# Two attention layers and their feed-forwards: experts read a transposed output product, raw rows enter attention 2, values weighed in fp16 halves

**Trace summary.** One profiled execution on the slowest core, in us unless ns is written; L12 is line 12 of the kernel. 1 busy time (PEld: TensorE's weight loads), 2 busy tenths in 40 slices (PEclk: granted clock), 3 DMA queues, 4 the chain that ended last, 5 costly groups with the idle time before them and its releaser, 6 DMA issues.

```text
span 90.7 us, 1488 instructions; the slowest of 8 cores (86.0 to 90.7 us)
## 1 busy us (share of the span) xinstructions
PE 78.1 (86%) x509; PEld 51.1 (56%) x509; DVE 52.8 (58%) x157; ACT 44.7 (49%) x105; POOL 30.0 (33%) x45
## 2 busy tenths in 40 slices
PE   5999999999997665759997839999997899799970
PEld 2428556875987222345675515499994356344640
DVE  0315553660459998999968063002426879898880
ACT  4010167986959699998541793440502052110600
POOL 0070200000199299518056891000001669700000
PEclk9999999999999999999999995555699999999999
DMA  0989998998960000000000000000000000000003
GB/s 12 167 293 334 318 307 277 427 244 293 361 228 11 11 4 0 0 0 0 0 0 0 0 0 0 7 0 0 0 0 0 0 4 0 0 7 0 0 9 111
DMA packets 2762, 7.76 MB, mean 86 GB/s; under 512 B 698, under 2 KB 1474, under 8 KB 2114
## 3 DMA queue, kind: packets, MB, share of 16 engines
q1 hardware_dynamic: 2610, 7.57, 26.7%
q10 hardware_dynamic: 144, 0.09, 0.3%
HBM read 7.40 MB, written 0.26 MB: 85 GB/s over the span
## 4 chain that ended last, share of the span: by engine, by line
PE 63%; DVE 20%; ACT 9%; issue 3%; POOL 1%; DVEq 0%; POOLq 0%; ACTq 0%
PE bank L468 12%; PE bank L578 12%; PE bank L453 8%; PE bank L557 5%; PE bank L406 4%; PE bank L393 3%; PE bank L437 3%; PE bank L421 2%; DVE e_acc L1093 2%; DVE f_hm L1017 2%; DVE e_xn L1052 2%; DVE f_hid L994 2%; PE bank L571 1%; ACT L697 1%; ACT L757 1%
## 5 line engine op out<-in xcount | busy, mean ns | idle before, releaser
L578 PE MATMUL bank<-warm 128*64 128x512 bf16 x43 | 15.6, 470 | 0.9 <-DVE minus_half L1102 0.9
L468 PEld LDWEIGHTS bank<-v_blocks,a0t_probsT 128*128 128x128 f32 x80 | 11.3, 226 | 0.8 <-issue 0.7
L468 PE MATMUL bank<-v_blocks,a0t_probsT 128*128 128x51 f32 x80 | 11.7, 311 | 0.0
L1238 POOL TENSOR_SCALAR w_r<-w,w_inv 128x512 f32<-128x512 f32 x8 | 5.5, 705 | 14.2 <-DVE w_deq L954 14.2
L1230 POOL TENSOR_TENSOR ew_low<-ew,ew_high 128x512 f16<-128x512 f32 x8 | 9.1, 1158 | 0.3
L578 PEld LDWEIGHTS bank<-warm 128*64 128x64 bf16 x43 | 4.7, 126 | 7.5 <-issue 5.4
L453 PE MATMUL bank<-first,a0t_probs 128*128 128x128 f32 x40 | 7.2, 331 | 1.6 <-ACT a0t_probs L697 1.5
L453 PEld LDWEIGHTS bank<-first,a0t_probs 128*128 128x128 f32 x40 | 5.7, 173 | 2.8 <-issue 2.7
L1093 DVE SCALAR_TENSOR_TENSOR e_acc<-bank,e_mix_w,e_acc 128x256 f32<-128x256 f32 x14 | 6.5, 479 | 0.9
L1211 POOL TENSOR_TENSOR e_rstd<-e_var_eps,minus_half 128x1 f32<-128x1 f32 x2 | 1.1, 554 | 16.8 <-DVE e_var_eps L1048 16.8
L926 DVE COPY a0t_probsT<-bank 128x512 f32<-128x512 f32 x4 | 2.8, 691 | 6.3 <-PE bank L453 6.3
(11 more groups left out here) (180 smaller groups left out, 163.2 us busy)
## 6 DMA issues: line engine op xcount, KB each, us to landing
w<-w SPq DMA_DIRECT2D x2, 1024.0 KB, 10.0
ew<-experts SPq DMA_DIRECT2D x2, 1024.0 KB, 17.0
layer_sb<-layer SPq DMA_DIRECT2D x1, 1024.0 KB, 12.0
b_sb<-b SPq DMA_DIRECT2D x1, 512.0 KB
first<-pack_a SPq DMA_DIRECT2D x1, 333.0 KB, 4.7
x_in<-x SPq DMA_DIRECT2D x2, 128.0 KB, 4.2
wq_sb<-wq SPq DMA_DIRECT2D x1, 256.0 KB, 5.5
wv_sb<-wv SPq DMA_DIRECT2D x1, 256.0 KB, 5.7
```

The costliest lines, as they stand in the source:

```text
L468: mm = pe.matmul(a.bank(3)[:, h * VW:(h + VH) * VW], a.probsT[:, c, :], v_blocks[a.layer][:, c, :, :].rearrange("p h w -> p (h w)"), start ...
L578: pe.matmul(bank[0:64, :], warm[:, :], warm[:, :].unsqueeze(1).to_broadcast([P, HALF // 64, 64]), start=True, stop=True)
L1238: G.tensor_scalar(piece(w12_r, n, i), piece(w12, n, i), w_inv[:, n:n + 1], MAGIC, ALU.mult, ALU.add).then_inc(s_round[n], 1)
```

**Starting point.**

- times of three runs, slowest core: 93.01, 93.34, 97.73 us; median 93.34 us
- span of the profiled execution, slowest core (core 0): 90.7 us; its own device time isn't listed apart from the three above
- spans of the other cores: 86.0 to 88.0 us
- mean granted TensorE clock, core 0; the others: 0.944; 0.961 to 0.980 of full
- busy share of core 0: TensorE matmul, VectorE, ScalarE, GpSimd: 86%, 58%, 49%, 33%
- the chain that ended last, share of the span: TensorE 63%, VectorE 20%, ScalarE 9%, issue 3%

**Computes.**

```python
x = x + tanh(g_xattn[0]) * L0_xattn(layernorm(x), ctx, ctx, ...)  # softmax(q k^T * 16**-0.5) v Wo, 16 heads of 16, 77 keys
x = x + tanh(g_ffn[0]) * L0_ffn(layernorm(x), w1, b1, w2, b2)
x = x + tanh(g_xattn[1]) * L1_xattn(layernorm(x), ctx, ...)       # scale 1 / 16**-0.5
x = x + tanh(g_ffn[1]) * L1_ffn(layernorm(x), router_w, router_b, expert_w, expert_b)

def L0_ffn(x, w1, b1, w2, b2):                                    # 256 -> 1024 -> 256
    h = bitlinear(x, w1, b1); h = gelu(h); return bitlinear(h, w2, b2)
def bitlinear(x, w, b):                                           # int8-like rows, ternary weights
    return act_quant(rmsnorm(x)) @ weight_quant(w).T + b
def L1_ffn(x, router_w, router_b, expert_w, expert_b):            # top 1 of 8 experts
    probs = softmax(x @ router_w.T + router_b); top1 = argmax(probs)
    return (x @ expert_w[top1].T + expert_b[top1]) * max(probs)
```

**Patch.**

- Weighing the values (both layers): probabilities and values are each split into an fp16 high and low part. One weighing is 30 fp16 products (high by high, high by low, low by high for 10 chunks) in place of 10 fp32 ones. ScalarE copies all three chunks of turned probabilities as the high part; VectorE subtracts them to make the low part. VectorE writes the value blocks of both layers.
- Attention 2: the query takes the raw rows, turned as soon as they are there; the query weights have their mean over the input rows taken off (`query_means`, `centre_queries`), which does the centring.
- Feed-forward: the first bias is a one-row matmul into the product's banks ahead of the product, with the bias times the reciprocal of the scale that is undone; the Gelu reads PSUM with that scale. VectorE's pass over the hidden rows is gone.
- Experts: their input is made transposed and centred in PSUM, as the centring blocks times the turned rows plus centred, gated output weights times the turned heads. The row's 1/deviation goes into the expert's weight. The router takes fp16 halves too; the chosen expert's bias is gathered by a 0/1 matrix.
- The orders of all engines are new, with 39 `keep_warm` matmuls in place of 43.

```diff
@@ TensorE: values and weighing
-    mm = pe.matmul(a.bank(3)[:, h * VW:(h + VH) * VW], a.probsT[:, c, :],
-                   v_blocks[a.layer][:, c, :, :].rearrange("p h w -> p (h w)"), start=(c == 0), stop=(c == PC - 1), ...)
+    def product(c, p, v):
+        h = FIRST_HEAD[c]
+        return pe.matmul(a.bank(3)[:, h * VW:(h + VH) * VW], a.probsT[p][:, c, :],
+                         v_blocks[a.layer][v][:, c, :, :].rearrange("p h w -> p (h w)"),
+                         start=(c == 0 and p == 0 and v == 0), stop=(c == PC - 1 and p == 1), skip_group_check=True)
+    # with_high(b): waits for s_probsT_high, product(c, 0, 0) and product(c, 0, 1) of up to 4 chunks
+    # with_low(b): waits for s_probsT_low, product(c, 1, 0)
+    with_high(0); with_high(1); with_low(0); with_high(2); with_low(1)
+    with_low(2).then_inc(a.s_heads_psum, 1)
@@ VectorE
+def probs_low(a, b):
+    dve.wait_ge(a.s_probsT_high, a.nth(b + 1, 3))
+    V.tensor_tensor(a.probsT[1][...], a.bank(b)[:, 0:n * P], a.probsT[0][...], ALU.subtract).then_inc(a.s_probsT_low, 1)
+def centre_queries(src):
+    dve.wait_ge(s_wq_mean_psum, 1)
+    V.scalar_tensor_tensor(wq[1], src..., -1.0 / D, wq[1], ALU.mult, ALU.add).then_inc(s_wq_centred, 1)
@@ feed-forward
-    V.scalar_tensor_tensor(f.hid[:, at], f.banks[1 + half][:, :], f.undo[:, 0:1], b1_sb[:, at], ALU.mult, ALU.add)
-    nc.scalar.activation(f.hid[:, at], f.hid[:, at], ACT.Gelu).then_inc(f.s_gel, 1)
+    V.reciprocal(f.undo[:, 1:2], f.undo[:, 0:1]).then_inc(f.s_undo, 1)
+    pe.transpose(f.banks[2][0:2 * STRIPE, 0:P], f.undo[:, 1:2].to_broadcast([P, 2 * STRIPE]), ident)
+    copy(f.undo_row[:, :], f.banks[2][0:2 * STRIPE, 0:P])
+    for half in range(2):
+        pe.matmul(f.banks[1 + half][:, :], f.undo_row[row, :], b1_sb[row, :], start=True, stop=False, ...)
+    nc.scalar.activation(f.hid[:, at], f.banks[1 + half][:, :], ACT.Gelu, scale=f.undo[:, 0:1]).then_inc(f.s_gel, 1)
@@ experts
-    V.tensor_scalar(e.xn[:, :], A1[e.t].x_out[:, :], e.mean_var[:, 0:1], e.rstd[:, 0:1], ALU.subtract, ALU.mult)
-    turn(e.xn, e.banks[0], e.s_xT_psum)
+def centre_turned(a):          # 4 fp32 matmuls 128x128: centring[:, int(k != o), :] by a.xT[:, k, :], into a.bank(2)
+def out_turned(a, e):          # 4 fp32 matmuls 128x128: wo_centred[:, k, o * P:(o + 1) * P] by a.headsT[:, k, :], onto them
+    copy(e.xT_high..., A1[e.t].bank(2)[:, 0:D]).then_inc(e.s_high, 1)
@@ TensorE's order, attention 2 and experts
-max_turn(A1[1]); keep_warm(2); subtract_max(A1[1]); weigh(A1[0]); probs_turn(A1[1]); heads_turn(A1[0])
-weigh(A1[1]); attn_out(A1[0]); keep_warm(1); heads_turn(A1[1]); attn_out(A1[1]); keep_warm(3)
-expert_turn(EX[0]); keep_warm(3); router(EX[0]); expert_pair(EX[0], 0); expert_turn(EX[1])
-expert_pair(EX[0], 1); router(EX[1]); mix_turn(EX[0]); expert_pair(EX[1], 0); ...
+max_turn(A1[1]); weigh(A1[0]); centre_turned(A1[0]); heads_turn(A1[0]); subtract_max(A1[1]); attn_out(A1[0])
+out_turned(A1[0], EX[0]); probs_turn(A1[1]); router(EX[0]); expert_pair(EX[0], 0); weigh(A1[1]); mix_turn(EX[0])
+centre_turned(A1[1]); heads_turn(A1[1]); bias(EX[0]); attn_out(A1[1]); out_turned(A1[1], EX[1])
+expert_pair(EX[0], 1); router(EX[1]); expert_pair(EX[1], 0); ...
```

More of the change, by code:

```diff
@@ L75, in __init__ @@
         self.probs = before.probs if before else sb(n + "probs", [P, PC * P])
-        self.probsT = before.probsT if before else sb(n + "probsT", [P, PC, P])
+        self.probsT = before.probsT if before else [sb(n + f"probsT{i}", [P, PC, P], F16) for i in range(2)]
         self.den_inv = sb(n + "den_inv", [P, H])
@@ L268, in flamingo_kernel @@
         k_blocks = [sb(f"k_blocks{n}", [P, C, SH, KEYS]) for n in range(2)]
-        v_blocks = [sb(f"v_blocks{n}", [P, PC, VH, VW]) for n in range(2)]
+        v_blocks = [[sb(f"v_blocks{n}_{i}", [P, PC, VH, VW], F16) for i in range(2)] for n in range(2)]
         abs_sum = sb("abs_sum", [P, 2, 4])
@@ L275, in flamingo_kernel @@
         w2t = w12_t[:, 1, :].rearrange("p (f d) -> p f d", f=FC)
+        rw_parts = sb("rw_parts", [P, 2, C, E], F16)
+        eb_parts = sb("eb_parts", [E, 2, D], F16)
+        wo_sum, wo_mean = (sb(n, [P, C]) for n in ("wo_sum", "wo_mean"))
+        wo_centred = sb("wo_centred", [P, C, D])
+        centring = sb("centring", [P, 2, P])
         ew_high = sb("ew_high", [P, C, E, D], F16)
@@ L312, in flamingo_kernel @@
         s_gate_b2 = sem("gate_b2_ready")
+        s_centring = sem("centring_blocks_ready")
+        s_wo_steps = sem("out_weight_mean_steps")
+        s_wo_centred = sem("out_weights_centred")
+        s_small_high = sem("router_and_bias_high")
+        s_small_low = sem("router_and_bias_low")
+        s_wq_mean_psum = sem("query_means_psum")
+        s_wq_centred = sem("query_weights_centred")
         s_ew_scaled = sem("experts_scaled")
@@ L372, in values @@
             def values(n, dst):
+                if n:
+                    pe.wait_ge(s_wq_centred, 1)
                 pe.wait_ge((s_wv0, s_layer1)[n], 16)
@@ L382, in value_rows @@
                 pe.wait_ge(s_v_low, n + 1)
[L383 to L389, removed]
+                for half in range(2):
+                    for c in range(PC):
+                        at = P * c % KEYS
+                        h = FIRST_HEAD[c]
+                        mm = pe.matmul(dst[half][:, c * VH * HD:(c + 1) * VH * HD], pick[:, at:at + P],
+                                       v_parts[:, half, h * HD:(h + VH) * HD], start=True, stop=True)
+                    mm.then_inc(s_v_psum, 1)
             def turn(src, dst, done):
@@ L396, in query_turn, with query_means @@
             def query_turn(a):
-                pe.wait_ge(a.s_stats, a.nth(3, 4))
-                turn(a.centred, a.banks[0], a.s_xT_psum)
+                if a.layer:
+                    pe.wait_ge(FF[a.t].s_x_out, 1)
+                    turn(a.x_in, a.banks[0], a.s_xT_psum)
+                else:
+                    pe.wait_ge(a.s_stats, 3)
+                    turn(a.centred, a.banks[0], a.s_xT_psum)
+            def query_means(dst):
+                pe.wait_ge(s_layer1, 16)
+                pe.wait_ge(s_fixed, 3)
+                for k in range(C):
+                    mm = pe.matmul(dst, ones[:, :], wq[1][:, k, :], start=(k == 0), stop=(k == C - 1))
+                mm.then_inc(s_wq_mean_psum, 1)
             def query(a):
-                pe.wait_ge((s_wq0, s_layer1)[a.layer], 16)
+                if a.layer:
+                    pe.wait_ge(s_wq_centred, 1)
+                else:
+                    pe.wait_ge(s_wq0, 16)
                 pe.wait_ge(a.s_xT, a.nth(1))
@@ L414, in scores @@
                 if a.layer == 0 and a.t == 1:
-                    pe.wait_ge(s_v[0], 1)
-                if a.layer == 1 and a.t == 0:
-                    pe.wait_ge(s_copy1, 2)
+                    pe.wait_ge(s_v[0], 2)
+                if a.layer == 1:
+                    pe.wait_ge(s_v[1], 2)
                 for o in range(C):
@@ L454, in probs_turn, with weigh, with_high, with_low @@
                     mm.then_inc(a.s_probsT_psum, 1)
[L456 to L466, removed]
-                    h = FIRST_HEAD[c]
-                    mm = pe.matmul(a.bank(3)[:, h * VW:(h + VH) * VW], a.probsT[:, c, :],
[L469 to L472, removed]
+            def weigh(a):
+                pe.wait_ge(s_v[a.layer], 2)
+                pe.wait_ge(s_v_ones, 4)
+                def product(c, p, v):
+                    h = FIRST_HEAD[c]
+                    return pe.matmul(a.bank(3)[:, h * VW:(h + VH) * VW], a.probsT[p][:, c, :],
+                                     v_blocks[a.layer][v][:, c, :, :].rearrange("p h w -> p (h w)"),
+                                     start=(c == 0 and p == 0 and v == 0), stop=(c == PC - 1 and p == 1), skip_group_check=True)
+                def with_high(b):
+                    pe.wait_ge(a.s_probsT_high, a.nth(b + 1, 3))
+                    for c in range(4 * b, min(4 * b + 4, PC)):
+                        product(c, 0, 0)
+                        product(c, 0, 1)
+                def with_low(b):
+                    pe.wait_ge(a.s_probsT_low, a.nth(b + 1, 3))
+                    for c in range(4 * b, min(4 * b + 4, PC)):
+                        mm = product(c, 1, 0)
+                    return mm
+                with_high(0)
+                with_high(1)
+                with_low(0)
+                with_high(2)
+                with_low(1)
+                with_low(2).then_inc(a.s_heads_psum, 1)
             def heads_turn(a):
@@ L494, in ff_turn, with undo_turn, hidden_bias @@
                 turn(f.xm, f.banks[0], f.s_xmT_psum)
+            def undo_turn(f):
+                pe.wait_ge(f.s_undo, 2)
+                pe.transpose(f.banks[2][0:2 * STRIPE, 0:P], f.undo[:, 1:2].to_broadcast([P, 2 * STRIPE]), ident).then_inc(f.s_undo_psum, 1)
+            def hidden_bias(f):
+                pe.wait_ge(f.s_undo_row, 1)
+                pe.wait_ge(s_b1, 32)
+                for half in range(2):
```

(140 more changed lines are left out.)

373 lines of the change are left out of this document (190 added, 183 removed).

**Forecast.** No single engine was taken to bound the kernel: TensorE leads attentions and experts, VectorE the feed-forward. The sum was 93.3 - 4.5 - 1 - 2 = 85.8 us, between 82.0 and 90.0.

**After the run.** Change in run time: -10.5%.

The changed kernel takes 83.59 us (median of four runs, 82.48 to 84.70) against 93.18 us before (four runs, 92.72 to 97.73): a ratio of 0.895, 95% interval 0.884 to 0.905. The forecast was 85.8 us. Two of the changed kernel's runs, near 84.7 us, were slow, with one core's mean clock at 0.938, and the ratio is that of fast runs.

What follows compares the result with a forecast made beforehand.

Steps and rivals of the forecast that it cites:

- The weighing, counted at 4.5 us: Both attentions: fp16 products shrink the weighings; about 1 us for each of two in attention 1, 2.5 us for the slow one.
- The feed-forward, counted at 1 us: Feed-forward: VectorE loses four hidden passes of about 0.7 us, two on the path; reciprocal, turned scale and bias matmul come back.
- The experts, counted at 2 us: Experts: first tile stops waiting for the second's weighing, statistics, normalisation and turning; output multiplied twice; TensorE gains filler; 2 us.
- Raw rows against value blocks, counted as even: Attention 2: queries no longer wait for statistics, which pays for the value blocks on VectorE; no net time counted.
- The way to the other side: VectorE's added work delays weighing and feed-forward about 5 us, low clock stays: 92.5 us; chances 0.10 within 2%, 0.07 slower.

**Why the total was right and its parts were not.**

The kernel went from 93.18 to 83.59 us, 9.6 us less, and 85.8 us was forecast. The main cause is double.

- Granted clock gives 2 to 4 us. With nothing but 16 matmuls that nothing reads put into TensorE's waits, the kernel before took 88.65 us, where without them it took 92.47 us in the median of seven runs and 90.88 us in the lowest.
- A shorter path gives the rest, 5 to 6 us: from 88.65 us so filled to 83.59 us in the changed kernel's median and 82.48 us in its lowest run.

The spans say the same. Cores that kept full clock have 85.0 to 85.8 us in runs of the kernel before and 78.3 to 79.5 us in the changed one, some 6.5 us less; on the slowest cores of the two profiles it is 10.1 us (90.7 to 80.6).

Between the first turning and the last matmul, at full clock, 77.34 us (core 1 of the filled kernel) became 68.96 us (core 6 of the changed one), 8.4 us less. A first turning that comes 1.0 us later takes some of it back. Perhaps half a us of it are the unread matmuls, as cores at full clock span 85.1 to 86.3 us with them and 85.0 to 85.8 us without. Tile 0 and tile 1 are the two halves of a core's rows, and attention 2 ends here where tile 1's output product starts:

| stage at full clock, us | before, filled | changed |
|---|---|---|
| attention 1 | 22.93 | 22.62 |
| feed-forward | 16.99 | 14.53 |
| attention 2, to tile 1's output product | 19.18 | 19.35 |
| experts, to the last matmul | 18.24 | 12.46 |

- **The weighing, counted at 4.5 us.** The pace was about right: 0.9 us was reckoned for 30 fp16 products, and they take about 1.1 on the slowest core where nothing holds them up. The term was mis-sized: 2.5 of its 4.5 us came from a weighing of 4.44 us, a row at half clock, whose price isn't the products' alone. With the fp32 weighing put back, the path at full clock grew by 2.7 us, 1.6 in attention 1 and 1.5 in attention 2, with 0.4 less behind them. Five cores then fell to half clock for some 13 us, which cost 5 us more and took the time to 90.0 us. So part of what the weighing gives is clock: 4.5 us is too much for the path and too little for both together, 6.4 us (90.03 less 83.59). Nor is the shrinking a gain by itself: in the kernel before, with its old orders, the halves alone made it slower, 95.0 against 91.4 us.
- **The feed-forward, counted at 1 us.** The stage lost 2.5 us. The bias on TensorE gives 1.6 of them: with the bias put back into VectorE's passes the stage took 16.11 us in place of 14.53. The forecast charged the reciprocal, the turned scale and the bias products against the gain of two passes of 0.7 us. No such charge shows in the 1.6 us, most likely because these products stand where TensorE had waited. What gave the other 0.9 us isn't shown.
- **The experts, counted at 2 us.** Here the forecast missed most: the stage lost 5.8 us. It held that TensorE gains filler and not less work, and so counted only the shorter wait of one tile. But the first tile's feeding, router and first pair of expert products went into attention 2, which took no longer with them (19.35 against 19.18 us). In that stage the filled kernel spent 4.14 us on unread matmuls and the changed one 1.02, and its weighings are shorter. TensorE's busy time behind it fell from 17.29 to 12.10 us, of which 1.67 us were unread matmuls. Filler that goes into another stage's waits is time. With the experts fed by finished rows in nearly the same new order the path grew by 1.3 us, so the transposed product is the smaller part.
- **What is left over.** If the parts add up, 2.7, 1.6 and 1.3 us of the 8.4 are accounted for. The other 3 us or so, over all stages, hold the new orders, the fewer unread matmuls, and router and bias products that are now fp16 (a router matmul lasts 166 ns in place of some 250). The order alone wasn't run, and no run takes these apart.
- **Raw rows against value blocks, counted as even.** The forecast let the earlier queries of attention 2 pay for the value blocks that VectorE now writes. No run separates them.
- **The start, not counted.** Seven more matmuls that nothing reads stand ahead of the first turning, which starts at 6.81 us on the changed kernel's core of the table and at 5.77 us on the filled one's. Without these and four of the next a core at full clock spans 77.2 us in place of 78.6 to 79.4, but six cores lose their clock in place of two, and no gain in time is shown: 82.52 us (81.28 to 83.44) beside 83.59 (82.48 to 84.70).
- **The way to the other side** was that VectorE's added work holds up the weighing and the clock stays low, 92.5 us. That is what happened to the halves in the old orders: TensorE waited 1.22 and 1.12 us for copies and for a row maximum behind the low halves, and all eight cores fell to half clock, with means of 0.888 to 0.980 where the kernel before had 0.944 to 0.980. In the changed kernel 1.54 us of low halves on VectorE do lie on the chain to one weighing, but the clock held on six cores of eight.

The forecast had no term for the clock as such. It saw the stretch at 0.53 of full clock and let the shorter weighing remove it. The runs show two things that bear on it. Filling the waits ahead of it removed it with the fp32 weighing still there. In the new order, with those waits left as they were, the shorter weighing cut it from some 13 us on five cores to 3.4 us on two. In the old orders the shorter weighing did not help. Two terms too small, one too large for the path, and the clock and the start left out came to within 2.2 us of the time; that is in part luck.

The Trainium skill, in "TensorE: Matmul & The Clock Gate", Part 1, says of the clock that "the default state is throttled, and activity releases the throttle". The filled kernel agrees: six of its eight cores stay at full clock after their start, where every core of the kernel before fell. The stretches of 10 and 13 us fit less well, as TensorE was recorded busy in 2.00 of every 2.00 us there and the clock stayed at half; for this kernel that measurement decides.

**What to carry to other kernels.**

Before a slow row is priced, look at its granted clock and at what TensorE did just before: a row at half clock may be a cost of the waits ahead of it, and that can be tried by filling those with unread matmuls, which here took the kernel before from 92.47 to 88.65 us. Judge a part of a change by cores that kept their clock, from a mark past the warm-up, as well as by the time: six such cores of the changed kernel agreed within 0.03 us, while its times moved by 2 us. A matmul that is made shorter pays only when its inputs and the work behind it come sooner too. The fp16 halves alone made the kernel before slower (95.0 against 91.4 us); in the new orders they are worth 2.7 us at full clock.

**What the runs showed of the hardware.**

Half clock, 1.2 of 2.4 GHz, can last long under full load. On one core of the kernel before it held for some 10 us, and with the fp32 weighing put back into the changed kernel for some 13 us on five cores, while TensorE was busy in 2.00 of every 2.00 us, with fp32 turnings and weighings for a good part.

The same instructions lead to different clocks on different cores. A stretch took 3.4 us on most cores of the kernel before and about 10 us on one. After the same wait of 1.50 us, ahead of the turning of attention 2's probabilities, two cores of the changed kernel fell to half clock and six did not; in the kernel before five fell there and three did not. What decides it isn't shown.

Weights in fp16 load in half the time of fp32 ones. These are the loads of the weighing on core 0 of the changed kernel and of the kernel before (busy us, mean ns), each with a part at half clock:

```profile
L492 PEld LDWEIGHTS bank<-v_blocks,a0t_probsT 128*128 128x128 f16 x120 | 4.1, 99 | 2.3 <-DVE a0t_probsT L1018 0.8
```

```profile
L468 PEld LDWEIGHTS bank<-v_blocks,a0t_probsT 128*128 128x128 f32 x80 | 11.3, 226 | 0.8 <-issue 0.7
```

At full clock the means are 96 ns (the changed kernel's core 6) and 192 ns (core 1 of the kernel before with its waits filled). The Trainium skill, "TensorE: Matmul & The Clock Gate", section "Weight-path perf modes — Fast Weight Load (FWL) and DoubleRow", says that weights of 128 columns that aren't fp32 load about twice as fast. These rows, at 2.0, agree in size; that this mode is what makes the difference isn't shown by a run.
